# Second graph layer: row-tiled products, sums kept by VectorE, and a new order at the turn of the sweeps

## What was changed

`x1_products` now makes both second-layer products with two matmuls, each of 64 rows and 128 columns (feature-major, into `turned` and `prod`); ScalarE copies four halves out, and four transposes (`x1_turn`) bring the neighbour part to nodes. The self part goes to `partial` instead of the accumulator, and VectorE adds the accumulator to it (`keep_agg2`). Own blocks of rows 0 and 1 are streamed where they were; those of rows 2 to 6 one block later. In the last row block `(7, 5)` is streamed once per layer, as `(7, 6)` was. At the turn of the sweeps VectorE sums, adds and normalises row 7 ahead of the counts, and `g2_product(7)` moves into the second block's stream.

```diff
             def x1_products(row):
...
-                nc.tensor.matmul(pair[1][0:F, :], w1x[F:P], act_t[F:P, :], start=(row == 0), stop=False,
-                                 skip_group_check=True)
-                nc.tensor.matmul(pair[0][F:P, :], w1x[0:F], act_t[0:F, :], start=(row == 0), stop=False,
-                                 skip_group_check=True)
-                to_nodes(act_t, w1a)
+                pe.wait_ge(self_kept, NB + 2 * row)
+                nc.tensor.matmul(turned[:, :], w1[0:F, :], act_t[0:F, :], start=True, stop=True, skip_group_check=True)
+                nc.tensor.matmul(prod[:, :], w1[F:P, :], act_t[F:P, :], start=True, stop=True,
+                                 skip_group_check=True).then_inc(prod_done, 1)
+
+            def x1_turn(row):
+                pe.wait_ge(feat_kept, NB + 2 * row + 2)
+                pe.wait_ge(self_kept, NB + 2 * row + 1)
+                turn(feat_t)
...
-                    if col >= r or (r, col) == (LAST, LAST - 1):
+                    if col >= r or (r, col) in ((LAST, LAST - 2), (LAST, LAST - 1)):
                         emit = first(pair, fresh)
...
                     if i == 0:
-                        stream((0, r, col), emit, {2: lambda: x1_products(row - 1)})
+                        between = {2: lambda: x1_products(row - 1)}
+                        if row < 3:
+                            between[3] = lambda: x1_turn(row - 1)
+                        stream((0, r, col), emit, between)
+                        if row < 3:
+                            own_part(row - 1)
+                    elif i == 1 and row > 2:
+                        stream((0, r, col), emit, {1: lambda: x1_turn(row - 1)})
                         own_part(row - 1)
...
-            stream((0, LAST, LAST - 1), second(banks[LAST % 3]), {2: lambda: x1_products(LAST)})
+            stream((0, LAST, LAST - 2), second(banks[LAST % 3]), {2: lambda: x1_products(LAST)})
+            stream((0, LAST, LAST - 1), second(banks[LAST % 3]), {1: lambda: x1_turn(LAST)})
             own_part(LAST)
...
-            stream((1, LAST - 2, LAST), second(two, True), {2: lambda: h2_turn(LAST)})
-            g2_product(LAST)
+            stream((1, LAST - 2, LAST), second(two, True),
+                   {2: lambda: h2_turn(LAST), 3: lambda: g2_product(LAST)})
             g2_kept(LAST)
...
+            def keep_agg2(row):                       # VectorE
+                dve.wait_ge(pair_read, owned[row])
+                dve.wait_ge(self_kept, NB + 2 * row + 2)
+                for half in range(2):
+                    lo, hi = (1 - half) * F, (2 - half) * F
+                    nc.vector.tensor_tensor(partial[lo:hi, row, :], banks[row % 3][half][lo:hi, :],
+                                            partial[lo:hi, row, :], ALU.add).then_inc(agg2_kept, 1)
...
-                for r, col in row_blocks(row, NB):
+                for i, (r, col) in enumerate(row_blocks(row, NB)):
+                    if i == 2:
+                        keep_agg2(row - 1)
                     if is_counted((0, r, col)):
                         count((0, r, col))
                 x1_sum(row)
-            count((1, LAST - 1, LAST))
+            x2_sum(LAST)
             y_and_norm(LAST)
             norm_last(NB)
-            count((1, LAST - 2, LAST))
+            count((1, LAST - 1, LAST))
             take_counts(LAST)
             x2_sum(LAST - 1)
             y_and_norm(LAST - 1)
             norm_last(NB + 1)
             take_counts(LAST - 1)
+            count((1, LAST - 2, LAST))
             take_column(LAST, LAST)
...
                 act.wait_ge(prod_done, NB + row + 1)      # ScalarE, per row of sweep 0
-                keep_cat(row, F)
-                act.wait_ge(pair_read, owned[row])
-                if row < LAST:
-                    for half in range(2):
-                        lo, hi = (1 - half) * F, (2 - half) * F
-                        nc.scalar.copy(partial[lo:hi, row, :], banks[row % 3][half][lo:hi, :]).then_inc(agg2_kept, 1)
+                if row > 0:
+                    act.wait_ge(turned_done, NB + row)
+                nc.scalar.copy(feat_t[0:F, :], turned[0:F, :]).then_inc(feat_kept, 1)
+                nc.scalar.copy(partial[F:P, row, :], turned[F:P, :]).then_inc(self_kept, 1)
+                nc.scalar.copy(feat_t[F:P, :], prod[F:P, :]).then_inc(feat_kept, 1)
+                nc.scalar.copy(partial[0:F, row, :], prod[0:F, :]).then_inc(self_kept, 1)
+                act.wait_ge(turned_done, NB + row + 1)
+                nc.scalar.copy(cat_part(row, F), by_tile(turned)).then_inc(cat_kept, 1)
...
-                if r == LAST:
-                    nc.scalar.activation(act_t[F:P, :], acc[r % 2][0][F:P, :], ACT.Tanh).then_inc(half_ready, 1)
-                    nc.scalar.activation(act_t[0:F, :], acc[r % 2][1][0:F, :], ACT.Tanh).then_inc(act_ready, 1)
-                else:
-                    act.wait_ge(pre_ready, 2 * NB + 2 * q)
-                    act.wait_ge(turned_done, NB + 2 * q)
-                    nc.scalar.activation(act_t[:, :], pre[:, :], ACT.Tanh).then_inc(act_ready, 1)
+                act.wait_ge(pre_ready, 2 * NB + 2 * q + 2)
+                act.wait_ge(turned_done, 2 * NB + 2 * q)
+                nc.scalar.activation(act_t[:, :], pre[:, :], ACT.Tanh).then_inc(act_ready, 1)
+                if r < LAST:
```

More of the change, by code:

```diff
@@ L141, in gnn_program @@
         w0 = sb("w0", [P, 2, P])
-        w1 = sb("w1", [P, P + F])
+        w1 = sb("w1", [P, P])
         w3 = sb("w3", [P, P])
-        w0a, w0x, w1a, w1x = w0[:, 0], w0[:, 1], w1[:, 0:P], w1[:, P:P + F]
+        w0a, w0x = w0[:, 0], w0[:, 1]
         bias = sb("bias", [P, F])
@@ L176, in gnn_program @@
         act_ready = sem("act_ready")
-        half_ready = sem("half_ready")
         agg2_kept = sem("agg2_kept")
@@ L312, in x1_products @@
                     pe.wait_ge(w1_in, 4 * 16)
-                pair = banks[row % 3]
                 pe.wait_ge(act_ready, row + 1)
                 pe.wait_ge(cat_kept, 2 * NB + row)
-                nc.tensor.matmul(pair[1][0:F, :], w1x[F:P], act_t[F:P, :], start=(row == 0), stop=False,
-                                 skip_group_check=True)
-                nc.tensor.matmul(pair[0][F:P, :], w1x[0:F], act_t[0:F, :], start=(row == 0), stop=False,
-                                 skip_group_check=True)
-                to_nodes(act_t, w1a)
+                pe.wait_ge(self_kept, NB + 2 * row)
[6 more added lines that the diff above has]
+                turn(feat_t)
             def own_part(row):
                 pe.wait_ge(cat_kept, 2 * NB + row + 1)
-                stream((0, row, row), second(banks[row % 3]))
+                stream((0, row, row), second(banks[row % 3], row == 0))
                 owned[row] = pairs[0]
@@ L329, in x2_turn @@
                 if r == LAST:
-                    pe.wait_ge(half_ready, 1)
+                    pe.wait_ge(cat_kept, 3 * NB)
                 turn(act_t)
@@ L339, in g2_product @@
                     pe.wait_ge(w3_in, 2 * 16)
-                pe.wait_ge(feat_kept, 2 * NB - r)
+                pe.wait_ge(feat_kept, 4 * NB - r)
                 if r < LAST:
@@ L512, in norm_last @@
                 if i > 0:
-                    dve.wait_ge(turned_done, i if i <= NB else 2 * i - NB)
+                    dve.wait_ge(turned_done, i if i < NB else 2 * i)
                 nc.vector.scalar_tensor_tensor(out=by_tile(node), in0=by_tile(centred), scalar=0.0,
@@ L543, in x1_sum @@
                                             ALU.add).then_inc(pre_ready, 1)
+            def keep_agg2(row):
[5 more added lines that the diff above has]
+                                            partial[lo:hi, row, :], ALU.add).then_inc(agg2_kept, 1)
             def x2_sum(r):
-                dve.wait_ge(pair_read, summed[r])
+                dve.wait_ge(pair_read, owned[LAST] if r == LAST else summed[r])
                 dve.wait_ge(norm_step, 6 * (NB + LAST - r))
-                dve.wait_ge(agg2_kept, 2 * (r + 1))
+                if r < LAST:
+                    dve.wait_ge(agg2_kept, 2 * (r + 1))
+                else:
+                    dve.wait_ge(self_kept, NB + 2 * NB)
                 for half in range(2):
@@ L557, in y_and_norm @@
                 x2 = by_half(turned[:, :])
-                dve.wait_ge(turned_done, NB + 2 * q + 1)
+                dve.wait_ge(turned_done, 2 * NB + 2 * q + 1)
                 for half in range(2):
@@ L580, in finish @@
             def finish(r):
-                dve.wait_ge(turned_done, 3 * NB + r + 1)
+                dve.wait_ge(turned_done, 4 * NB + r + 1)
                 if r > 0:
@@ L614, in _ @@
             nc.vector.memset(w0[:, :, :], 0.0).then_inc(blank_made, 1)
-            nc.vector.memset(w1[:, :], 0.0).then_inc(blank_made, 1)
             nc.vector.memset(w3[:, :], 0.0).then_inc(blank_made, 1)
@@ L706, in keep_feats @@
             def keep_feats(i):
```

(7 more changed lines are left out.)

## The program it belongs to

```python
deg = jnp.maximum((adj != 0).sum(-1), 1.0) ** -0.5
h = relu(layernorm(x))
for k in range(2):                                   # two layers, W[k] is 128x64
    h = tanh(concat([adj @ h, h], axis=1) @ W[k])
x = x + h
h = relu(layernorm(x))
x = x + relu((h - deg[:, None] * (adj @ h)) @ W3 + b)
```

## The kernel as it stood

| | |
|---|---|
| median of 3 runs | 1422.55 us (1422.33 to 1422.88) |
| profiled execution, its own time | 1423.31 us |
| its span in the trace | 1421.4 us |
| TensorE matmul (PE) busy | 1401.4 us, 99% |
| VectorE (DVE) busy | 755.5 us, 53% |
| ScalarE (ACT) busy | 71.0 us, 5% |
| loads of the matrix (q1), share of 16 DMA engines | 92.9% |
| chain that ended last | PE 94%, DMA 4% |
| granted TensorE clock | 0.999 of full speed |

### Its profile

The page is one execution under the profiler, slowest core; times in us unless marked ns, Lnnn a source line. Parts: engine busy times, 40 slices in busy tenths (PEclk is TensorE's granted clock), DMA queues, the critical chain, the costliest instruction groups (busy, mean ns, idle before and its releaser), DMA issues.

```text
span 1421.4 us, 12093 instructions
## 1 busy us (share of the span) xinstructions
PE 1401.4 (99%) x4944; PEld 555.1 (39%) x4944; DVE 755.5 (53%) x755; ACT 71.0 (5%) x118; POOL 40.3 (3%) x25
## 2 busy tenths in 40 slices
PE   6999999999999999999999999999999999999998
PEld 3333333433433343444433444344343333333333
DVE  5322533635925558829934666738357514645234
ACT  2200000000000000000001001000000000000000
POOL 2100000000000000000000000000000000000020
PEclk9999999999999999999999999999999999999999
DMA  9999999999979997957956997989989999999998
GB/s 365 421 421 421 421 421 422 421 420 421 422 305 396 410 376 298 422 226 312 385 215 248 421 393 267 418 337 395 411 336 407 411 421 421 422 421 421 420 421 342
DMA packets 77143, 542.07 MB, mean 381 GB/s; under 512 B 9376, under 2 KB 9632, under 8 KB 11552
## 3 DMA queue, kind: packets, MB, share of 16 engines
q1 hardware_dynamic: 76176, 541.10, 92.9%
q10 hardware_dynamic: 912, 0.20, 0.1%
HBM read 539.16 MB, written 2.10 MB: 381 GB/s over the span
## 4 chain that ended last, share of the span: by engine, by line
PE 94%; DMA 4%; DVE 0%; ACT 0%; issue 0%; POOL 0%; POOLq 0%
PE acc L225 60%; PE side L225 29%; DMA ring<-in_adj 4%; PE prod L283 2%; PE turned L277 1%; PE side L307 1%; PE acc L389 1%; PE acc L316 0%; DMA xres<-in_x 0%; PE side L316 0%; PE prod L292 0%; ACT cat L713 0%; POOL rstd L785 0%; DVE centred L502 0%; DVE act_t L514 0%
## 5 line engine op out<-in xcount | busy, mean ns | idle before, releaser
L225 PE MATMUL acc<-ring,cat 128*128 128x512 f32 (+1 forms) x2752 | 918.8, 596 | 4.7 <-DMA ring<-in_adj 2.8
L528 DVE SCALAR_TENSOR_TENSOR tally<-ring,tally 128x1024 uint8<-128x1024 f32 x504 | 617.3, 1225 | 123.8 <-DMA ring<-in_adj 94.1
L225 PEld LDWEIGHTS acc<-ring,cat 128*128 128x128 f32 (+1 forms) x2752 | 361.5, 165 | 528.6 <-issue 517.8
L225 PE MATMUL side<-ring,cat 128*64 128x512 f32 (+1 forms) x1696 | 423.3, 595 | 0.1
L225 PEld LDWEIGHTS side<-ring,cat 128*64 128x64 f32 (+1 forms) x1696 | 144.2, 144 | 261.3 <-issue 259.5
L573 DVE TENSOR_TENSOR partial<-partial,side 128x512 f32<-128x512 f32 x34 | 23.4, 687 | 153.3 <-PE side L225 153.3
L525 DVE TENSOR_SCALAR tally<-ring 128x1024 uint8<-128x1024 f32 x8 | 5.6, 694 | 118.1 <-DMA ring<-in_adj 118.1
L785 POOL TENSOR_TENSOR rstd<-var,minus_half 128x8 f32<-128x8 f32 x16 | 29.0, 1810 | 1311.6 <-DVE var L508 1311.6
L542 DVE TENSOR_TENSOR pre<-acc,partial 64x512 f32<-64x512 f32 x12 | 8.3, 688 | 78.8 <-PE acc L225 78.6
L551 DVE TENSOR_TENSOR pre<-acc,partial 64x512 f32<-64x512 f32 x14 | 9.6, 689 | 73.8 <-PE acc L225 73.6
L741 ACT ACTIVATE act_t<-pre 128x512 f32<-128x512 f32 x8 | 5.1, 632 | 532.2 <-DVE pre L542 532.2
(11 more groups left out here) (62 smaller groups left out, 180.1 us busy)
## 6 DMA issues: line engine op xcount, KB each, us to landing
ring<-in_adj SPq DMA_DIRECT2D x512, 1024.0 KB, 13.0
xres<-in_x SPq DMA_DIRECT2D x8, 256.0 KB, 16.1
out<-xres SPq DMA_DIRECT2D x7, 256.0 KB, 17.9
out<-xres SPq DMA_DIRECT2D x2, 128.0 KB, 1.7
w<-in_w ACTq DMA_DIRECT2D x6, 16.0 KB, 8.6
w<-in_w ACTq DMA_DIRECT2D x2, 32.0 KB, 7.2
bias<-in_b ACTq DMA_DIRECT2D x1, 32.0 KB, 12.2
```

What stands on the lines that cost most here:

```text
L225: return nc.tensor.matmul(out, weights, ring[:, n % RING, s, half * HALF:(half + 1) * HALF], start=start, stop=False, skip_group_check=True)
L528: nc.vector.scalar_tensor_tensor(out=tally[:, row], in0=tile_in, scalar=0.0, in1=tally[:, row], op0=ALU.not_equal, op1=ALU.add).then_inc(c ...
```

## Measured

New time over old: 0.9973, so close to no change.

| | before | after |
|---|---|---|
| median of 8 runs each | 1423.11 us | 1419.21 us |
| profiled execution, its own time | 1423.31 us | 1418.87 us |
| its span | 1421.4 us | 1417.0 us |
| TensorE matmul busy | 1401.4 us | 1399.0 us |
| VectorE busy | 755.5 us | 765.7 us |

The ratio is 0.9973, 95% interval 0.9964 to 0.9981: 3.9 us faster, between 2.7 and 5.1 us. The forecast was 1419.2 us, worked out from 1422.55 us, the median of the first three of the eight runs before.

What follows compares the result with a forecast made beforehand. Loads were taken to set the pace to about 198 us, then TensorE, 99% busy. Products 2.4 us plus turn 1.2 minus row 1's 0.3 gave 3.3 us saved: 1419.2 us expected, 1416.8 to 1422.6 in 8 of 10.

Steps and rivals of the forecast that it cites:

- the forecast sum: Whole kernel: 2.4 us from the products plus 1.2 at the turn minus 0.3 at row 1, 3.3 us faster.
- Loads set the pace up to 198 us, and TensorE from there: Whole kernel: the chain follows transfers to about 198 us, absorbing row 0's changes; then TensorE, 99% busy, is the limit.
- The pair of row tiles runs side by side: Second-layer products: the new pair, its row tiles sharing columns, should take the same 1.01 us as the old self pair.
- The strongest way to lose: Second-layer products: row tiles run one after the other, 0.86 us more in seven rows, 1425 us; no separate chance given.
- 0.34 us per row, 2.4 us in seven rows: Second-layer products, transposes and switch: 1.75 us instead of 2.09, saving 0.34 us per row, 2.4 us over seven.
- the same estimate of a switch: TensorE's stream around the transposes: one more switch into the stream costs about 0.15 us.
- 0.3 us back, because row 1 turns one step after its products: Row 1's turn: three ScalarE copies of 0.58 us don't quite fit into 1.72 us, costing 0.3 us.
- The wait for row 7's tanh stays: Turn of the sweeps: the wait stays, since a sum and one activation replace a cast and two half activations.
- The third product's wait, 1.2 us, is gone: Turn of the sweeps: g2_product a quarter block later loses TensorE's 1.16 us wait for cat, worth 1.2 us.
- Splitting block (7, 5), holding twelve slots and counting 10 us later cost nothing: Last row and sweep 0's end: the split takes 14 us either way; slots and counts cost transfers with slack to 1066 us.

## Afterwards

### Why the prediction was right

The main cause of the 3.9 us (interval 2.7 to 5.1) is TensorE's own order of work, in two places. Between the start of row 1's products and row 7's transposes at the turn of the sweeps TensorE needs 551.83 us instead of 553.87, 2.04 less: 1.83 because a row's second-layer products take less of it, and 0.21 because row 7's transposes wait less for the tanh. And the third product of row 7, put between two quarters of a block instead of behind the block, loses its wait for ScalarE's copies: that stretch takes 16.45 us instead of 17.68, 1.23 less. Together 3.27 us; the forecast sum was 3.3.

Each half was shown by a kernel without the other. With everything but the new products (and VectorE's sums, which go with them) the seven rows took 553.86 us and the turn 16.45 us; with only the third product put back behind its block, the turn took 17.69 us, with the same 1.16 us wait for `cat` as before the change, and the seven rows 552.37 us. These are readings of one trace each. The medians, 1422.18 and 1420.90 us against 1423.02 before, go the same way, but the first is within the noise of no change.

Point by point:

- *Loads set the pace up to 198 us, and TensorE from there.* It held. In five traces the products of row 1 start between 198.35 and 199.70 us, and they show no order by kernel: the earliest has the old weight load, and three kernels whose programs are the same up to there start them at 198.70, 199.23 and 199.54 us. The 1.0 us by which the changed kernel's trace is ahead of the trace before is of the size of that scatter, so the 4.4 us between these two traces may overstate the change by about that much.
- *The pair of row tiles runs side by side.* It held: two matmuls of 64 rows and 128 columns start within 0.01 us of each other, and the stream resumes 1.06 us after the pair's start, against 2.09 us for the old pair and four products. The strongest way to lose that the forecast named, one tile after the other at 0.86 us more per row and 1425 us in all, did not come. The Trainium skill, page "TensorE: Matmul & The Clock Gate", Part 3 (packing small matmuls), says of 32x32 tiles that several matmuls run concurrently in the same array, and draws tiles in different row groups as overlapping; the trace agrees for tiles of 64 rows, 0.00 to 0.01 us between starts.
- *0.34 us per row, 2.4 us in seven rows.* This term was too large. The pair takes 1.06 us rather than 1.01, so a row gains 2.09 - 1.06 - 0.59 - 0.15 = 0.29 us by the same estimate of a switch. The starts of the products, and of the transposes at the turn, give the gain of each row (us):

| | row 1 | row 2 | row 3 | row 4 | row 5 | row 6 | turn |
|---|---|---|---|---|---|---|---|
| before | 199.70 | 305.99 | 418.80 | 469.46 | 530.61 | 636.41 | 753.57 |
| after | 198.70 | 304.69 | 417.20 | 467.56 | 528.59 | 634.28 | 750.53 |
| gain to the next | 0.30 | 0.30 | 0.30 | 0.12 | 0.11 | 0.91 | |

  The 0.91 us hold rows 6 and 7 and the 0.21 us of the tanh, so the products gained 1.83 us in all. Row 4 lost 0.17 us to a load: the weight load below waited for it, and with VectorE's counts put back in front of row 7's sum, where the stream ran on, row 4 gained 0.28 us. With the third product put back behind its block TensorE waited 0.48 us for a load in the same block. With the old products and the own blocks just as late no such wait is in the trace, so that the own blocks' ring slots, held one block longer, bring it about is not shown.

```profile
478.11 0.20 PEld L224 LDWEIGHTS side<-ring,cat 128*64 128x64 f32 x4 [0.83 <-DMA ring<-in_adj]
```

  Row 5's 0.11 us is not scatter: from its products to row 6's all three kernels with the new products take 105.69 us, and both with the old ones 105.80. A block of 128 weight columns follows there. Ahead of it the four old products took 0.99 us to the stream's next matmul instead of 1.08, and the stretch of stream that the transposes cut took 14.13 us instead of 13.88 uncut, a switch of 0.25 us where row 1's took the forecast's 0.15.
- *0.3 us back, because row 1 turns one step after its products.* It did not happen. Row 1's transposes start 1.87 us after the stream resumed, which is the quarter block of 1.72 us and the switch of 0.15 that the forecast itself counted elsewhere. ScalarE's copies overlap a little: the third of the halves starts 1.09 us after the first and is done 1.79 us after the stream resumed, in time.

```profile
199.87 0.58 ACT L768 COPY feat_t<-turned 64x512 f32<-64x512 f32 x1 [3.09 <-PE prod L317]
200.47 0.58 ACT L769 COPY partial<-turned 64x512 f32<-64x512 f32 x1
200.96 0.58 ACT L770 COPY feat_t<-prod 64x512 f32<-64x512 f32 x1
```

- *The wait for row 7's tanh stays.* Nearly: it fell from 0.67 to 0.46 us. The sum and one activation take 2.07 us together; the cast of the counts and two half activations, in their place before, took 2.28. ScalarE casts the counts ahead of the sum now, since it no longer waits for the own block first.
- *The third product's wait, 1.2 us, is gone.* Measured 1.23.
- *Splitting block (7, 5), holding twelve slots and counting 10 us later cost nothing.* It held: the kernel with all of that and the old products needs 553.86 us for the rows, as before. With the counts back in front of row 7's sum and all else changed the kernel took 1419.76 us, the same as the changed kernel within the intervals; VectorE was then done 9.75 us ahead of the sum, so that part of the change is worth nothing either way.

So the sum came out right because its errors cancel: 0.6 us too much for the products against a 0.3 us wait that did not come and 0.2 us of the tanh's wait that was not counted. The mechanism held in both places. The exact hit of the median is luck a second time: the forecast started from 1422.55 us, three runs of the kernel before, which took 1423.11 us in eight, 0.56 more; and the measured change, 3.9 us, is 0.6 more than the sum, well inside its interval.

### What to carry to other kernels

When one engine is busy 99% of the span, cut its timeline at the same few instructions in both kernels and compare stretches. The turn took 17.68 and 17.69 us in the two traces with the wait and 16.45 in the three without it; the seven rows took 553.86 and 553.87 us with the old products and 551.67 to 552.37 with the new, the spread being waits for loads. Eight runs of each kernel left 2.4 us of interval. Two products with 64 rows of contraction belong in two row tiles: here they took 1.06 us together, with 0.59 for the transposes and 0.15 to 0.25 for the switch, where the self pair in 64x64 tiles took 1.01 and the neighbour part another 1.08. A product whose result another engine must copy belongs ahead of the last piece of independent work, not behind it. And a part of a change can be worth nothing although its reason sounds good: VectorE had 20 us free where counts were moved out of its way.

### What was not expected of the hardware

The load-paced start scatters: row 1's products started at 198.35, 198.70, 199.23, 199.54 and 199.70 us in five traces, with no order by kernel, about as much as the turn's half of this change is worth. The kernels at 198.70, 199.23 and 199.54 us run the same program up to there. At the end loads and TensorE meet within a microsecond: in the last block TensorE waited 0.96 us for a load in the kernel without the new products and not at all in the changed one. In sweep 0's last row VectorE has become as close. Its new sum of the self part waits 14.52 us for TensorE, and the counts behind it run without a gap up to row 7's first-layer sum, which waited 22.14 us without work in the kernel before. ScalarE's tanh is done at 729.04 us, and the products that need it start at 729.18.

```profile
663.71 1.41 DVE L561 TENSOR_TENSOR partial<-acc,partial 64x512 f32<-64x512 f32 x2 [14.52 <-PE acc L224]
665.05 62.01 DVE L539 SCALAR_TENSOR_TENSOR tally<-ring,tally 128x1024 uint8<-128x1024 f32 x48
726.98 1.40 DVE L553 TENSOR_TENSOR pre<-acc,partial 64x512 f32<-64x512 f32 x2
728.41 0.63 ACT L764 ACTIVATE act_t<-pre 128x512 f32<-128x512 f32 x1 [81.45 <-DVE pre L553]
```
